# Edge attention of a graph layer: queries expanded by two fp32r products instead of three bf16 ones, position rows in four small slots, a ring of 36 steps

## The chip, the cores and the metric
One core of a Trainium2 chip runs the whole program. The metric is the device time in microseconds (us) of one launch. TensorE is called PE here, VectorE DVE, ScalarE ACT, GpSimd POOL and SyncE SP, as in the profile.

## The reference, cut to what matters
3,125 nodes of 256 numbers, 53,125 edges sorted by their target `dst`, 8 heads of 32. All is float32.

```python
xn = layernorm(x)
q, k, v = (xn @ W_qkv + b_qkv) split by head              # 3125 x 8 x 32 each
scores = einsum("ehd,ehd->eh", k[src], q[dst]) / sqrt(32)
probs = softmax of scores over the edges of one dst
message = segment_sum(v[src] * probs, dst)
x = x + concat([xn, message]) @ W_out + b_out + linear_attention(xn)
x = x + mixture_of_experts(layernorm(x))                  # top 1 of 8, capacity, two products
```

## The kernel before
**Three stages, one after the other.** `project_stage` (0 to about 150 us) norms x, makes q, k and v, writes the rows of k and v to a table in HBM (`kv_tab`), keeps q in SBUF and builds the tables of the edges. `edge_stage` (about 154 to 816 us) does the attention over the edges. `late_stage` (from 816 us on) does the output product and the experts.

**Steps, batches, chunks.** 128 edges are one step; a step has edges of one window of 128 targets only. There are 440 steps. Four steps are a batch (`BS`, 110 batches) and four batches a chunk (`CH` = 16 steps, 28 chunks). Each engine runs its own written-out list of iterations, `body(at)`, with `at.first` from 0 to 116; engines meet at semaphores alone. "Phase" is `at.first` mod 4.

**The way of batch b.**
- POOL: four indirect DMAs (L878), one per step, gather 128 rows of `kv_tab` (2 KB each) into the ring `kv`, which has 40 steps, that is 10 batches. The gather of batch g waits until batch g - 10 has been weighted.
- DVE: `one_hot` (L1021) compares `rel_wide`, the position of each edge in its window spread over all partitions, with the partition's number. The result `hotT` is bf16, has 8 slots, and is made two iterations ahead.
- PE: `expand` (L1162) makes the q row of each edge as a product of `hotT` with the window's q. q is held in three bf16 parts (`q3`), so a step takes three products of 128x128 with 128x256, a batch twelve. The window's place is a register. Iteration i expands batch i + 1 into the one `ps_q`.
- DVE: `multiply` (L1103, kv x ps_q) and `score` (L1111) in iteration b.
- Once a chunk, in phases 0 and 1: the running maxima and the exponentials. PE `turn_scores` (L1172), DVE `sweep` (L1056 on), PE `turn_ends` and `carry_columns`, DVE `run_rows`, `shift` (L1081 to L1095), ACT `take_rise`, `take_exp`, `take_probs`, `take_factor`, PE `turn_back`.
- Six iterations after its expansion: DVE `weight` (L1040), ACT `take_hot` (L954) and `take_sums` (L958). In the next one PE `add_up`: per step a product in fp32 (L1213) into one of three PSUM banks and a tiny product that opens the next bank (L1217, the "mark"), which waits for ACT's `flush` (L964) of the step before.

PE and ACT run this order in one iteration:

```python
# PE                                        # ACT
[phase 0: turn_scores]                      [mixes]
4 x add_up, turn_hot after the second       [phase 1: take_rise]
[phase 3: load_steps: 16 registers]         4 x flush
[phase 0: carry_columns]                    [phase 1: take_exp, take_probs, take_factor]
[phase 1: turn_back, spread_rise]           take_hot, take_sums
expand(batch i + 1)                         [phase 2: load_table: 16 registers]
[mixes]
```

DVE: `rescale` (once a chunk), `weight`, `sweep` (phase 0), `shift` (phase 1), `multiply`, `run_rows` (phase 0), `score`, `one_hot` of batch i + 2.

"Mixes" are small products of the linear attention in iterations 0 to 4, handed from PE to ACT and back. POOL's batch 6 waits for the last of them (`mix_act`, L910), since their weights lie in the ring until then. Positions come to `rel_wide` by SP: 28 loads of a chunk (512 KB each), two slots.

Of the kernel before, what the change touches and what calls it, by code (L numbers as in the profile page):

```python
# [6 lines left out]
F32R = mybir.dt.float32r  # L7
# [6 lines left out]
P = 128  # L14
# [7 lines left out]
RING = 40  # L22
# [107 lines left out]
def gps_layer(nc, x, src, dst, W_qkv, b_qkv, W_out, b_out, Wq, bq, Wk, bk, Wv, bv, Wfc, bfc,  # L130
# [4 lines left out]
    with top:  # L135
# [25 lines left out]
        with ExitStack() as first:  # L161
            sb, _, _ = allocators(nc, first)
            tile = 3 * D // 2
            t["q3"] = sb("q3", [P, z.NB * tile + 1])[:, :].bitcast(BF16)
# [34 lines left out]
def project_stage(nc, z, t, x, src, dst, W_qkv, b_qkv, W_out, b_out, Wq, bq, Wk, bk, Wv, bv, Wfc, bfc,  # L199
# [13 lines left out]
    with ExitStack() as st:  # L213
# [19 lines left out]
        q_rest = sb("q_rest", [P, 2, D])  # L233
# [56 lines left out]
        kv_ready, q_left, q_split, gram_done = (sem("kv_ready"), sem("q_left"),  # L290
                                                        sem("q_split"), sem("gram_done"))
# [8 lines left out]
        with nc.Block() as block:  # L300
            @block.gpsimd
            def _(pool):
# [61 lines left out]
                for n in range(NB):  # L364
# [9 lines left out]
                    low = [t["q3"][:, (3 * n + m) * D:(3 * n + m + 1) * D] for m in range(3)]  # L374
# [66 lines left out]
            def _(act):  # L441
# [28 lines left out]
                for n in range(NB):  # L470
                    if n == 1:
                        load_mix()
                    if n + 1 < NB:
# [3 lines left out]
                    act.activation(t["q3"][:, 3 * n * D:(3 * n + 1) * D].rearrange("p (a h c) -> p a h c", a=2, c=DH),  # L477
                                   heads[:, :, :, 0:DH], ACT.Copy)
# [18 lines left out]
            def _(dve):  # L497
# [82 lines left out]
                def seams():  # L580
# [22 lines left out]
                    c.add(dve.tensor_scalar(t["node_bank"][:, 0:SPAD], window[:, :], float(16 * 3 * D), None, ALU.mult))  # L603
# [33 lines left out]
                for n in range(NB):  # L637
# [8 lines left out]
                    if n >= 2:  # L646
                        dve.wait_ge(q_split, 2 * (n - 1))
                    dve.tensor_tensor(q_rest[:, n % 2, :].rearrange("p (a h c) -> p a h c", a=2, c=DH),
                                      heads[:, :, :, 0:DH],
                                      t["q3"][:, 3 * n * D:(3 * n + 1) * D].rearrange("p (a h c) -> p a h c", a=2, c=DH),  # L650
                                      ALU.subtract).then_inc(q_left, 1)
# [121 lines left out]
def edge_stage(nc, z, t, kv_tab, rel_rows):  # L773
# [11 lines left out]
    with ExitStack() as st:  # L785
        sb, ps, sem = allocators(nc, st)
        kv = t["kv"]
        rel_wide = sb("rel_wide", [P, 2, CH * P], BF16)
        hotT = sb("hotT", [P, HOTS, BS * P], BF16)
        hot = sb("hot", [P, 2, BS * P])  # L790
        prod = sb("prod", [P, BS, D])
# [4 lines left out]
        below = ex = sb("below_top", [P, P])  # L796
        probs = sb("probs", [P, 2, CH, H])
# [3 lines left out]
        picked = sb("picked", [P, 2, CH])  # L801
# [27 lines left out]
        bias_col = sb("bias_col", [P, KD])  # L829

        landed = [sem(f"landed{r}") for r in range(BODY)]
        rel_in = [sem(f"rel_in{r}") for r in range(2)]
        issued = t["issued"]
        hotT_ready, hot_turned, hot_ready = sem("hotT_ready"), sem("hot_turned"), sem("hot_ready")
# [29 lines left out]
        with nc.Block() as block:  # L864
# [20 lines left out]
            @block.sync  # L885
            def _(sp):
                def load_rel(at, chunk):
                    start = at.chunk(CH, CH * chunk)
                    rows_of = rel_rows[start:start + CH, :] if at.i is None else rel_rows[bass.ds(start, CH), :]
                    slot = (at.first // BC + chunk) % 2  # L890
                    sp.dma_start(rel_wide[:, slot, :], rows_of.rearrange("s e -> (s e)").partition_broadcast(P))\
                        .then_inc(rel_in[slot], 16)

                for n in range(2):
                    load_rel(At(None, 0), n)

                def body(at):
                    chunk = at.first // BC
                    if at.first % BC == 1 and chunk + 2 < CJ:
                        sp.wait_ge(hotT_ready, at.chunk(BC, BC))  # L900
                        load_rel(at, 2)

                over(sp, body)
# [1163 lines left out]
```

## Time and profile before

| | |
|---|---|
| median of 3 runs | 1137.81 us (1132.15 to 1140.0) |
| the profiled execution, its own time | 1138.17 us |
| its span, first to last instruction | 1136.4 us, mean clock of TensorE 0.936 |
| PE busy / DVE / ACT / POOL, share of the span | 85% / 69% / 42% / 55% |
| edge stage | first gather at 154.81, last gather at 758.09, last multiply at 775.30 us |

Times in rows are us from the start of the span; the profiled execution took 1.8 us more than its span. A row of the timeline gives start, duration, engine, line, operation, tiles and shape, the count of merged instructions and, in brackets, the idle time of the engine just before it with what ended it.

### The profile page before, as it was taken

To read this page: it belongs to the slowest core of one execution; us is meant where nothing else is said; L and a number is where in the kernel's file an instruction comes from. 1 tells how busy PE (TensorE), PEld (TensorE's weight loads), DVE (VectorE), ACT (ScalarE), POOL (GpSimd) and SP (SyncE) were. 2 spreads that over 40 slices of the span, in tenths; PEclk is the share of its full clock that TensorE was granted. 3 is DMA by queue.
4 is the path that set the end of the run, shared out by engine and by line. 5 is a ranking of instruction groups with operands and counts; after the bars stand their busy time and mean duration, and the time that the engine had idled before them with its cause. 6 is when DMAs were issued, how large, how long until landed. Compare 5 with 4: busy or idle time off the path is not lost. (4 is left out here: it accounts for less than half of the span.)

```text
span 1136.4 us, 22680 instructions
## 1 busy us (share of the span) xinstructions
PE 966.4 (85%) x5840; PEld 714.4 (63%) x5840; DVE 789.5 (69%) x1582; ACT 480.2 (42%) x1195; POOL 623.3 (55%) x653
## 2 busy tenths in 40 slices
PE   3888938888989888988989889888899739999995
PEld 2665715566656665665666656656577518888885
DVE  4436325888878887888787878885256737887784
ACT  1322301444444444444343434444413347776672
POOL 4522346777777777777777777750124542222332
PEclk9999968999999999999998999998699959999998
DMA  6443587777777777777777777750167322554430
GB/s 208 151 105 128 173 254 205 217 217 209 222 215 215 217 227 213 214 213 225 214 213 218 222 214 212 218 155 1 51 190 238 120 95 82 134 151 131 121 81 2
DMA packets 94392, 195.69 MB, mean 172 GB/s; under 512 B 18501, under 2 KB 49919, under 8 KB 94276
## 3 DMA queue, kind: packets, MB, share of 16 engines
q0 software_dynamic: 41200, 120.02, 37.8%
q1 hardware_dynamic: 50522, 71.83, 19.7%
q10 hardware_dynamic: 2554, 2.38, 0.6%
q8 instruction: 62, 1.02, 0.4%
q14 instruction: 54, 0.44, 0.1%
HBM read 169.28 MB, written 28.66 MB: 174 GB/s over the span
## 5 line engine op out<-in xcount | busy, mean ns | idle before, releaser
L878 POOL DMA_INDIRECT kv<-kv_tab,src_step x440 | 465.7, 1058 | 150.0 <-issue 133.1
L964 ACT ACTIVATE xacc<-ps_acc x441 | 172.4, 391 | 326.1 <-PE ps_acc L1217 234.1
L1213 PE MATMUL ps_acc<-weighted,hot 128*128 128x264 f32 x880 | 300.3, 449 | 9.5 <-DVE ps_acc L1033 2.4
L1162 PE MATMUL ps_q<-q,hotT 128*128 x1320 | 193.8, 290 | 68.4 <-issue 30.1
L1162 PEld LDWEIGHTS ps_q<-q,hotT 128*128 128x128 bf16 x1320 | 127.3, 100 | 117.0 <-issue 77.9
L1213 PEld LDWEIGHTS ps_acc<-weighted,hot 128*128 128x128 f32 x880 | 141.3, 202 | 58.8 <-issue 38.5
L1103 DVE TENSOR_TENSOR prod<-kv,ps_q 128x1024 f32<-128x1024 f32 x110 | 133.8, 1216 | 30.4 <-issue 14.9
L1040 DVE TENSOR_TENSOR weighted<-kv,probs 128x1024 f32<-128x1024 f32 x110 | 133.9, 1217 | 16.4 <-PE ps_acc L1217 8.5
L1624 POOL DMA_INDIRECT out_dram<-yb,token x32 | 53.1, 1658 | 153.1 <-DVE yb L1900 152.8
L1111 DVE TENSOR_REDUCE scores<-prod 128x32 f32<-128x1024 f32 x110 | 133.2, 1211 | 2.9
L1217 PE MATMUL ps_acc<-ident 128*128 128x2 bf16 x440 | 74.9, 170 | 1.7 <-ACT xacc L964 0.9
L2013 PE MATMUL ps_y<-w_hi,hid_hi 128*128 128x256 f32 x256 | 72.7, 284 | 0.3 <-DVE w_lo L1876 0.3
L1217 PEld LDWEIGHTS ps_acc<-ident 128*128 128x128 bf16 x440 | 44.3, 101 | 44.4 <-issue 28.1
L2013 PE MATMUL ps_y<-w_hi,hid_lo 128*128 128x256 f32 x256 | 72.1, 281 | 0.0
L2013 PE MATMUL ps_y<-w_lo,hid_hi 128*128 128x256 f32 x256 | 72.0, 281 | 0.0
L713 PE MATMUL ps_qkv<-w_part,xnT_now 128*128 128x384 f32 x300 | 69.4, 368 | 0.0
L954 ACT ACTIVATE hot<-ps_hot 128x512 f32<-128x512 bf16 x110 | 65.3, 594 | 1.8 <-PE ps_acc L1217 1.0
L1908 DVE TENSOR_TENSOR hid_lo<-hid,hid_hi 128x512 fp32r<-128x512 f32 x64 | 44.1, 689 | 23.0 <-ACT hid_hi L1712 23.0
L1056 DVE TENSOR_TENSOR_SCAN fwd<-pen,ps_acc 128x128 f32<-128x128 bf16 x28 | 11.8, 421 | 65.8 <-PE ps_acc L1172 65.8
L713 PEld LDWEIGHTS ps_qkv<-w_part,xnT_now 128*128 128x128 f32 x300 | 53.3, 199 | 4.6 <-issue 4.6
L2013 PE MATMUL ps_h<-xbT_hi,w_hi 128*128 128x490 f32 x128 | 52.9, 413 | 2.1 <-DVE xbT_lo L1864 2.1
L1710 ACT ACTIVATE hid<-ps_h,b1T 128x489 f32<-128x489 f32 x64 | 43.0, 672 | 19.0 <-PE ps_h L2013 15.4
(318 smaller groups left out, 1606.2 us busy)
## 6 DMA issues: line engine op xcount, KB each, us to landing
w_raw<-in_L_ffn_w_dram SPq DMA_DIRECT2D x16, 1024.0 KB, 5.4
rel_wide<-rel_rows SPq DMA_DIRECT2D x28, 512.0 KB, 5.8
kv<-kv_tab,src_step POOLq DMA_INDIRECT x440, 3.9
xnT_rows<-xnT_now SPq DMA_DIRECT2D x25, 256.0 KB, 2.3
kv_tab<-kv SPq DMA_DIRECT2D x25, 256.0 KB, 2.1
hid_hi<-xnT_rows SPq DMA_DIRECT2D x25, 256.0 KB, 3.5
x_buf<-kv SPq DMA_DIRECT2D x8, 520.0 KB, 7.5
xb<-x_buf SPq DMA_DIRECT2D x8, 520.0 KB, 5.2
```

The source lines that it names most:

```text
L713: pe.matmul(ps_qkv[:, n % 2, a, 0:W3], xnT_now[:, n % 3, x_part * KD + k, :], w_parts[w_part][:, k, a * W3:(a + 1) * W3], start=(x_part + ...
L878: pool.indirect_dma_start(kv[:, BS * g % RING + m, :], None, kv_tab, bass.IndirectOffsetOnAxis(ap=t["src_step"][:, column:column + 1], axi ...
L954: act.activation(hot[:, g % 2, :], turned_hot, ACT.Copy).then_inc(hot_ready, 1)
L964: act.activation(t["acc"][:, tile, :], ps_acc[:, bank, 0:W], ACT.Copy).then_inc(flushed, 1)
L1040: dve.tensor_tensor(weighted[:, g % 2, :, :].rearrange("p s (h c) -> p s h c", c=DH + 1)[:, :, :, 0:DH], values(ring(g)), probs[:, g // BC ...
L1103: dve.tensor_tensor(by_head(prod[:, :, :]), keys(ring(g)), by_head(ps_q[:, :, :]), ALU.mult)\
L1111: dve.tensor_reduce(scores[:, g // BC % 2, g % BC * BS * H:(g % BC + 1) * BS * H] .rearrange("p (s h) -> p s h", h=H), by_head(prod[:, :, ...
L1162: last = pe.matmul(ps_q[:, m, :], hotT[:, g % HOTS, m * P:(m + 1) * P], t["q3"][:, bass.ds((steps[m] >> 4) + part * D, D)], start=(part == ...
L1213: pe.matmul(ps_acc[:, bass.ds(bank, 1), 0:W], hot[:, (at.first - SUM) % 2, m * P:(m + 1) * P], weighted[:, (at.first - SUM) % 2, m, :], st ...
L1217: pe.matmul(ps_acc[:, bass.ds(fresh, 1), W:W + 2], t["ident16"][:, :], t["ident16"][:, 0:2], start=True, stop=True, skip_group_check=True) ...
L1624: pool.indirect_dma_start(out, bass.IndirectOffsetOnAxis(ap=token[:, e % 2, q:q + 1], axis=0), yb[:, e % 2, q, :], None, bounds_check=N - ...
L2013: last = pe.matmul(out_ps, a, b, start=(n == 0), stop=(n == len(passes) - 1))
```

## The change
- q is kept as two parts in fp32r (`q2`): ACT writes the rounded part, DVE the rest of the subtraction straight into the second. POOL's two operations per tile in the project stage (L376, L378) and the buffer `q_rest` are gone.
- `expand` does two products per step, eight a batch, with an fp32r copy of the one-hot matrix, `hotR`. ACT makes that copy (`copy_one_hot`, 128x512, bf16 to fp32r) for batch i + 1 near the start of its iteration i, before `take_rise` and the flushes. `hotR` has one slot, so the copy waits until PE has expanded the batch before.
- The ring `kv` has 36 steps (9 batches).
- `rel_wide` has four slots of one batch; SP issues 110 loads of 128 KB, each four batches ahead.
- `below_top` now shares `fwd`, `picked` shares `wide`, `probs` and `bias_col` lie in an unused tile of `acc`. `sweep` waits for `back_turned` of the chunk before; `shift` no longer does.

```diff
-RING = 40
+RING = 36
@@ project_stage, POOL, per tile of 128 nodes
-                    pool.wait_ge(q_left, n + 1)
-                    pool.tensor_copy(low[1], q_rest[:, n % 2, :]).then_inc(q_split, 1)
-                    pool.wait_ge(q_split, 2 * n + 1)
-                    pool.tensor_tensor(low[2], q_rest[:, n % 2, :], low[1], ALU.subtract).then_inc(q_split, 1)
@@ project_stage, ACT and DVE
+                    act.activation(q_part(n, 0), heads[:, :, :, 0:DH], ACT.Copy)
+                    dve.tensor_tensor(q_part(n, 1), heads[:, :, :, 0:DH], q_part(n, 0), ALU.subtract).then_inc(q_left, 1)
@@ edge_stage
-        rel_wide = sb("rel_wide", [P, 2, CH * P], BF16)
+        rel_wide = sb("rel_wide", [P, BC, BS * P], BF16)
+        hotR = sb("hotR", [P, 1, BS * P], F32R)
-        below = ex = sb("below_top", [P, P])
+        below = ex = fwd
-        picked = sb("picked", [P, 2, CH])
+        picked = wide
@@ SP
+                for g in range(BC):
+                    load_rel(g)
+                def body(at):
+                    g = at.first
+                    if g + BC < BATCHES:
+                        sp.wait_ge(hotT_ready, g + 1)
+                        load_rel(g + BC)
@@ ACT
+                def copy_one_hot(g):
+                    act.wait_ge(hotT_ready, g + 1)
+                    if g >= 1:
+                        act.wait_ge(q_ready, g)
+                    act.activation(hotR[:, 0, :], hotT[:, g % HOTS, :], ACT.Copy).then_inc(hotR_ready, 1)
@@ ACT body, after mixes and before take_rise and the flushes
+                    if first + 1 < BATCHES:
+                        copy_one_hot(first + 1)
@@ DVE
+                    dve.wait_ge(rel_in[g % BC], 16 * (g // BC + 1))
                     if g >= HOTS:
                         dve.wait_ge(hot_turned, at.batch(1, 1 - HOTS))
+                        dve.wait_ge(hotR_ready, at.batch(1, 1 - HOTS))
@@ PE expand
-                    pe.wait_ge(hotT_ready, at.batch(1, 1))
+                    pe.wait_ge(hotR_ready, at.batch(1, 1))
                     if g:
                         pe.wait_ge(prod_done, at.batch())
                     for m in range(BS):
-                        for part in range(3):
-                            last = pe.matmul(ps_q[:, m, :], hotT[:, g % HOTS, m * P:(m + 1) * P],
-                                             t["q3"][:, bass.ds((steps[m] >> 4) + part * D, D)],
-                                             start=(part == 0), stop=(part == 2))
+                        for part in range(2):
+                            last = pe.matmul(ps_q[:, m, :], hotR[:, 0, m * P:(m + 1) * P],
+                                             t["q2"][:, bass.ds((steps[m] >> 4) + part * D, D)],
+                                             start=(part == 0), stop=(part == 1))
```

## Rows read from the trace of the kernel before

**Rows 1.** Stretches of the edge stage: length, busy time (count) of PE, PEld, DVE, ACT, POOL; PEclk, DMA, GB/s
```profile
188.20:342.60 154.40, 134.60 (x855) 94.39 (x856) 128.06 (x199) 64.39 (x191) 120.38 (x112) 0.95 0.73 213
342.60:560.80 218.20, 194.44 (x1241) 134.77 (x1240) 180.51 (x274) 96.55 (x285) 169.36 (x160) 0.96 0.75 218
560.80:758.00 197.20, 175.06 (x1097) 120.73 (x1097) 160.25 (x247) 85.52 (x253) 151.99 (x143) 0.95 0.73 213
607.50:620.00 12.50, 12.18 (x53) 8.56 (x54) 7.12 (x17) 2.75 (x8) 9.57 (x10) 0.59 0.72 199
```
**Rows 2.** Timeline of POOL: first gathers of batches 6 and 34, the late wait, the last gather
```profile
188.18 0.95 POOL L878 DMA_INDIRECT kv<-kv_tab,src_step  x1 [3.33 <-ACT out_bias L910]
...
342.68 0.94 POOL L878 DMA_INDIRECT kv<-kv_tab,src_step  x1 [0.30 <-issue]
...
730.85 0.94 POOL L878 DMA_INDIRECT kv<-kv_tab,src_step  x1 [2.03 <-DVE weighted L1040]
...
758.09 0.95 POOL L878 DMA_INDIRECT kv<-kv_tab,src_step  x1 [0.30 <-issue]
```
**Rows 3.** Timeline of DVE: the multiply of batches 6, 34, 80, 84, 92, 95, 96, 106, 109
```profile
199.17 1.22 DVE L1103 TENSOR_TENSOR prod<-kv,ps_q 128x1024 f32<-128x1024 f32 x1 [0.20 <-PE ps_q L1162]
352.52 1.22 DVE L1103 TENSOR_TENSOR prod<-kv,ps_q 128x1024 f32<-128x1024 f32 x1 [0.44 <-PE ps_q L1162]
610.92 1.21 DVE L1103 TENSOR_TENSOR prod<-kv,ps_q 128x1024 f32<-128x1024 f32 x1
637.24 1.21 DVE L1103 TENSOR_TENSOR prod<-kv,ps_q 128x1024 f32<-128x1024 f32 x1
681.68 1.21 DVE L1103 TENSOR_TENSOR prod<-kv,ps_q 128x1024 f32<-128x1024 f32 x1
696.03 1.22 DVE L1103 TENSOR_TENSOR prod<-kv,ps_q 128x1024 f32<-128x1024 f32 x1
703.46 1.22 DVE L1103 TENSOR_TENSOR prod<-kv,ps_q 128x1024 f32<-128x1024 f32 x1
757.14 1.22 DVE L1103 TENSOR_TENSOR prod<-kv,ps_q 128x1024 f32<-128x1024 f32 x1 [0.17 <-PE ps_q L1162]
775.30 1.21 DVE L1103 TENSOR_TENSOR prod<-kv,ps_q 128x1024 f32<-128x1024 f32 x1
```
**Rows 4.** Timeline of PE in the chunk from 681 us: three expansions, what follows, the wait after load_steps
```profile
684.59 1.48 PE L1162 MATMUL ps_q<-q,hotT 128*128 x12
685.91 0.61 PE L1213 MATMUL ps_acc<-weighted,hot 128*128 128x264 f32 x2
...
689.82 1.60 PE L1162 MATMUL ps_q<-q,hotT 128*128 x12
691.46 0.71 PE L1213 MATMUL ps_acc<-weighted,hot 128*128 128x264 f32 x2
...
700.50 1.86 PE L1162 MATMUL ps_q<-q,hotT 128*128 x12 [1.52 <-issue]
702.21 0.30 PE L1172 MATMUL ps_acc<-ident,scores 128*128 128x128 f32 x1
```
**Rows 5.** The chain that ended last: one stretch of fp32r products of 128x128 with 128x256
```profile
1018.98 11.40 PE ps_y L2013 x96
```
**Rows 6.** Timeline of ACT, same chunk: flush, take_hot, exp
```profile
688.89 0.30 ACT L968 ACTIVATE below_top<-below_top 128x128 f32<-128x128 f32 x1
...
694.26 0.59 ACT L954 ACTIVATE hot<-ps_hot 128x512 f32<-128x512 bf16 x1
...
696.05 0.39 ACT L964 ACTIVATE xacc<-ps_acc  x1 [1.05 <-issue]
```
**Rows 7.** Weight loads by line and form, 200 to 760 us, then 14 to 150 us
```profile
L1162 PEld LDWEIGHTS ps_q<-q,hotT 128*128 128x128 bf16 x1201 | 114.8, 99 | 88.8 <-issue 53.1
...
L713 PEld LDWEIGHTS ps_qkv<-w_part,xnT_now 128*128 128x128 f32 x300 | 53.3, 199 | 4.6 <-issue 4.6
```

**Rows 8.** Waits in 400 to 750 us: who waited for whom, us in total, times, longest
```profile
DVE fwd L1056 <- PE ps_acc L1172: 41.1, 16, 3.3
```

More of the change, by code:

```diff
@@ L162, in gps_layer @@
             sb, _, _ = allocators(nc, first)
-            tile = 3 * D // 2
-            t["q3"] = sb("q3", [P, z.NB * tile + 1])[:, :].bitcast(BF16)
+            t["q2"] = sb("q2", [P, z.NB * 2 * D + 1], F32R)
             t["src_step"] = sb("src_step", [P, z.SPAD], I32)
@@ L289, in project_stage, with q_part @@
         xnT_high, w_high, w_ready = sem("xnT_high"), sem("w_high"), sem("w_ready")
-        kv_ready, q_left, q_split, gram_done = (sem("kv_ready"), sem("q_left"),
-                                                        sem("q_split"), sem("gram_done"))
+        kv_ready, q_left, gram_done = sem("kv_ready"), sem("q_left"), sem("gram_done")
+        def q_part(n, part):
+            return t["q2"][:, (2 * n + part) * D:(2 * n + part + 1) * D].rearrange("p (a h c) -> p a h c", a=2, c=DH)
         rows_sent = [sem(f"rows_sent{r}") for r in range(3)]
@@ L373, in _ @@
                         roots({1: 3, 4: 4, 8: 5}[n])
-                    low = [t["q3"][:, (3 * n + m) * D:(3 * n + m + 1) * D] for m in range(3)]
-                    pool.wait_ge(q_left, n + 1)
-                    pool.tensor_copy(low[1], q_rest[:, n % 2, :]).then_inc(q_split, 1)
-                    pool.wait_ge(q_split, 2 * n + 1)
-                    pool.tensor_tensor(low[2], q_rest[:, n % 2, :], low[1], ALU.subtract).then_inc(q_split, 1)
                 pool.wait_ge(rstd_ready, len(parts))
@@ L602, in seams @@
                                                    in1=is_open[0:1, 0:SPAD:CH], op0=ALU.add, op1=ALU.mult))
-                    c.add(dve.tensor_scalar(t["node_bank"][:, 0:SPAD], window[:, :], float(16 * 3 * D), None, ALU.mult))
+                    c.add(dve.tensor_scalar(t["node_bank"][:, 0:SPAD], window[:, :], float(16 * 2 * D), None, ALU.mult))
                     for a in range(2):
@@ L828, in edge_stage @@
         gate_bias = ps_q[0:1, 2, 0:X]
-        bias_col = sb("bias_col", [P, KD])
+        bias_col = t["acc"][:, NB + 1, 2 * CH * H:2 * CH * H + KD]
         landed = [sem(f"landed{r}") for r in range(BODY)]
-        rel_in = [sem(f"rel_in{r}") for r in range(2)]
+        rel_in = [sem(f"rel_in{r}") for r in range(BC)]
         issued = t["issued"]
-        hotT_ready, hot_turned, hot_ready = sem("hotT_ready"), sem("hot_turned"), sem("hot_ready")
+        hotT_ready, hot_turned, hot_ready, hotR_ready = (sem("hotT_ready"), sem("hot_turned"), sem("hot_ready"),
+                                                         sem("hotR_ready"))
         q_ready, prod_done, score_done = sem("q_ready"), sem("prod_done"), sem("score_done")
@@ L886, in _, with load_rel @@
             def _(sp):
[L887 to L895, printed above, removed]
+                def load_rel(g):
+                    sp.dma_start(rel_wide[:, g % BC, :],
+                                 rel_rows[BS * g:BS * (g + 1), :].rearrange("s e -> (s e)").partition_broadcast(P))\
+                        .then_inc(rel_in[g % BC], 16)
+                for g in range(BC):
+                    load_rel(g)
                 def body(at):
[L898 to L901, printed above, removed]
+                    g = at.first
+                    if g + BC < BATCHES:
+                        sp.wait_ge(hotT_ready, g + 1)
+                        load_rel(g + BC)
                 over(sp, body)
@@ L1007, in body @@
                         mixes[first]()
+                copy_one_hot(0)
                 over(act, body)
@@ L1055, in sweep @@
                     dve.wait_ge(scores_turned, at.chunk())
+                    if at.first >= 2 * BC:
+                        dve.wait_ge(back_turned, at.chunk(1, -1))
                     dve.tensor_tensor_scan(fwd[:, :], pens(at, "pen"), turned_scores, -BIG, ALU.add, ALU.max)\
```

17 lines of the change are left out of this document (3 added, 14 removed).

## The prediction
> **What bounds the kernel now.** The change touches the edge stage above all, so I read that stage alone, in this order. First the stretches of the stage [rows 1]: PE is busy in 87 to 89% of each, DVE in 81 to 83%, and POOL in 77 to 78% by its own time. That does not say which one sets the end, since POOL also spends 0.30 us between any two gathers, which no row counts as busy. So, second, the pace of the two sides, taken from start times.
>
> The gather side: from the first gather of batch 6 (188.18) to that of batch 34 (342.68) are 28 batches, 5.52 us each; from there to the last gather of batch 109 (758.09) are 303 gathers, 415.4 us less one wait of 2.03 (1.73 above the usual gap), 5.46 us per batch [rows 2]. A chunk of four batches thus takes 21.8 to 22.1 us.
>
> The PE/DVE side: the multiply of batch 6 starts at 199.17, that of batch 34 at 352.52, that of 106 at 757.14 [rows 3]. That is 5.48 us per batch in the first part (21.9 per chunk) and 5.62 in the second (22.48 per chunk). So in the first part the multiplies follow the gathers, and in the second they fall behind. Batch 34 is multiplied 4.2 us after its last gather has ended (348.33 = 342.68 plus the batch's 5.65), batch 109 16.3 us after 759.04, its last gather's end [rows 2, 3]. **The whole gap is 12.1 us.** No speed-up of PE, DVE or ACT in this stage can bring more than that, as POOL's instructions are not touched.
>
> Third, what holds the PE/DVE side back. In a chunk at the full clock (batch 92 to 96) it takes 21.78 us [rows 3], which is the gather pace. The second part's mean is 0.70 above it. These are the stretches in which the clock granted to TensorE is 1.2 instead of 2.4 GHz: the mean of the three stretches is 0.95, so about 54 of 570 us lie at the lower level, and the chunk around 607 to 620 us (clock 0.59, 10.2 us at the lower level) takes 26.32 us instead of 21.78 [rows 1, 3]. So 1 us at the lower level costs 0.44 us there, and 0.35 on average (18 chunks x 0.70 = 12.6 us for 36 of such us).
>
> Fourth, where in the chunk PE is ahead of the rest: before every `sweep` DVE waits for PE's `turn_scores`, 41.1 us in 16 times, 2.6 us each [rows 8]. PE comes late because after its last mark it first loads 16 registers (1.52 us idle) and then expands [rows 4].
>
> **The expansion.** From the first product of an expansion to the next instruction's start PE takes 1.32, 1.64 and 1.71 us, mean 1.56 for twelve products, 0.130 each [rows 4]. The trace has no product of a bf16-made fp32r matrix with a register address. Bounds: from below the stream of fp32r products of the same shape, 11.40 / 96 = 0.119 each [rows 5], eight are 0.95; from above one weight load after the other, 0.188 to 0.199 each for such a form [rows 7], eight are 1.5 to 1.6. I take 8 x 0.130 = 1.04, since both the stream and the present expansion are nearer to it, and each product keeps its register work. That saves 0.52 us per batch (0 to 0.61).
>
> Where it counts. (a) Phases 3 to 0: the chain mark, load_steps, expansion, `turn_scores`, `sweep` is all PE with DVE waiting [rows 4, 8]: 0.52 saved. (b) Phase 0 to 1: `shift` follows on DVE after `weight` without a wait, so the multiply of phase 1 gains nothing. (c) Phase 1 to 2: the multiply waits for PE's expansion, which waits for `turn_back`, which waits for ACT's exp (688.89) [rows 6]. (d) Phase 2 to 3: the multiply of batch 95 starts with no wait (696.03) [rows 3]: DVE sets it, 0 saved.
>
> **The copy on ACT.** 128x512 to fp32r: nearest is `take_hot`, 0.59 us for as many elements from PSUM [rows 6]; bounds 0.4 to 0.7 us. ACT is 42 to 44% busy [rows 1], but the copy stands at a bad place: it waits for the end of PE's expansion, and behind it in ACT's queue stand `take_rise` and four flushes, for which PE's marks wait, and at the end `take_exp` and `take_hot`. In phases 2 and 0 the first flush, now done during PE's expansion, moves to about 0.6 us after it; PE's second mark comes 1.1 us after it (0.54 per add, the mark itself 0.03 behind), and flushes run 0.74 apart. That fits with about 0.3 us to spare: 0, and up to 0.3 per iteration if the copy takes 0.9. In phase 1 `take_rise` (two operations, 0.64) follows the copy: expansion ends at 685.5 and is seen at 685.7, copy to 686.3, rise to 686.9, flushes at 686.9, 687.7, 688.4, 689.1, exp at 689.43 instead of 688.89: +0.54, which eats (c). In phase 3 ACT's own register load (1.05 us idle [rows 6]) comes ahead of the copy: first flush at 696.9 instead of 696.05, last mark about 0.25 later. This takes half of (a).
>
> Sum per chunk at the full clock: -0.52 (a), 0 (b), +0.54 - 0.52 (c), 0 (d), +0.25 for the last mark of phase 3: **-0.25, 21.78 becomes 21.53.** With the same 0.70 for the lower clock it is 22.23; the gather pace of 21.8 to 22.1 lies just below.
>
> **The rule that speaks against it.** Loads of the bf16 one-hot take 99 ns, those of fp32r-shaped operands 199 [rows 7]. The Trainium skill (TensorE: Matmul & The Clock Gate, "Weight-path perf modes") says the fast weight load is for 128 weights of a type that is not FP32, and the trace agrees. If loads were not hidden behind products, an expansion would stay at 1.5 us. The fp32r stream at 0.119 each [rows 5] says that they are hidden; the case is a rival below.
>
> **The other edits.** Ring of 36: POOL then waits for batch g - 9 to be weighted. In the first part it has room: batch 34 is gathered at 342.68, and batch 25 was weighted soon after the multiply of batch 30 or 31, 9 us before. In the second part POOL would wait a batch earlier, but there it is ahead by 12 us and its gathers are not awaited: 0; it costs only if POOL is the bound and a multiply is over 9 us late. Position rows: 110 loads instead of 28 are 82 more issues on SP, which has nothing else in the stage; each is issued four batches (22 us) ahead of its use and 128 KB can't take longer than a chunk's 512 KB: 0. The new wait on `hotR_ready` in `one_hot` is for a copy made six iterations before: 0. Shared homes: `sweep`'s new wait is for the chunk before, three iterations old: 0.
>
> Mixes (iterations 0 to 4): POOL's batch 6 stands 3.33 us for them [rows 2]. Now each expansion there waits for ACT's mix copies and then for the one-hot copy, +1 to 1.2 us in three iterations, less 0.5 each for the shorter expansion; the expansions of batches 0 and 1 start earlier, since the first position rows are a quarter as large and eight products at the low clock end about 0.9 sooner, and the expansion of batch 4 waits for the multiply of batch 3 either way. 0, bounds -0.5 and +2, which would go straight into the end.
>
> Project stage: PE sets it there, POOL's two operations per tile lie beside it, and the stage ends with SP's stores; 0 (bounds -0.5, +0.5). Late stage: untouched.
>
> **Sum.** First part, batches 6 to 34, gather-bound: 0. Second part: 18 chunks x (22.48 - 22.23) = 4.5 us less. 1138.2 (the profiled execution's own time, 0.4 above the median) - 4.5 = **1133.7 us**.
>
> **Rivals.**
> 1. *The gathers set the pace all through.* If the copy's delays are covered, each chunk falls under 21.8 and the whole gap goes: 1138.2 - 12.1 = 1126.1. For it: the full-clock chunk is already at the gather pace, and multiplies of the first part show that the two sides couple closely. Against it: the lower clock stays.
> 2. *The clock falls more often (slower than before).* PE issues a third fewer products in its expansions; its rest between marks and expansion stays. The mechanism is in the trace: at 607 to 620 us the clock was at the lower level right after the idle register load of phase 3. Place: phases 3 and 0 of each chunk. Price: 0.40 us per us at the lower level. The gain of 4.5 is gone at 11 more such us (mean clock 0.943 instead of 0.953); with twice as much as before (54 more) it costs 21: 1155. Against it: in the first part PE also had time to spare and the clock was not lower than in the second, 0.95 against 0.96 and 0.95 [rows 1].
> 3. *The expansion doesn't get cheaper, or the copy is dear.* Loads set eight products (1.5 us), or the copy takes 1 us: then (a) brings 0.06 and the flush delays remain, a full-clock chunk takes 21.78 - 0.06 + (0.54 - 0.06) + 0.25 = 22.45, with 0.70 23.15. Against 22.48 over 18 chunks and 21.9 over 7 that is +12 and +9: 1159. For it: the load times; against it: the stream of fp32r products.
>
> **Chances.** Forecast 0.45, rival 1 0.22, rival 2 0.20, rival 3 0.13. The range takes in rival 1 with half a per cent for the scatter of single medians below it, and most of rival 2: 1122 to 1155. A measurement of this kernel can tell about 1%, 11 us. Faster by over 1% (under 1126.4) is most of rival 1 and a small part of the forecast's spread, 0.22; slower by over 1% (over 1149) half of rival 2 and most of rival 3, 0.21; the rest 0.57.
>
> **What would show it.** The expansion, eight products in 1.0 to 1.1 us; the copy, about 0.6 us on ACT, in phase 1 straight ahead of `take_rise`; exp half a us later against the expansion before it; DVE's wait ahead of `sweep` down from 2.6 to about 2.3 us; the multiply of batch 109 at 770.8, the last gather near 758, and so a lag of 12 instead of 16 us. The forecast is wrong if the mean clock of the stage leaves 0.94 to 0.96, if the last gather itself moves by more than 3 us, or if PE waits at its second mark in every iteration.

## The result: slower by 2.9%, and the profile after

| | before | after |
|---|---|---|
| median, same chip | 1134.98 us (4 runs) | 1165.89 us (4 runs, 1161.81 to 1171.64) |
| ratio to before, 95% interval | | 1.0289 [1.0251, 1.0327] |
| the profiled execution, its own time | 1138.17 | 1171.64, span 1169.9 |
| first gather of batch 6 | 188.18 | 196.95 |
| last gather | 758.09 | 792.50 |
| multiply of batch 6 / 109 | 199.17 / 775.30 | 207.25 / 804.87 |

The forecast was 1133.7 with a range to 1155, so the time lies outside it, on the slower side. A second measurement of the same kernel beside the last experiments gave 1.023 [1.0192, 1.0268].

Where it went, by start times: the multiply of batch 109 starts 29.6 us later. 8.1 of them are there at batch 6 already, and 21.5 are added over the 103 batches between. The gathers (the first of batch 6, then the last of all):

```profile
196.95 0.94 POOL L870 DMA_INDIRECT kv<-kv_tab,src_step  x1 [13.20 <-ACT out_bias L900]
...
792.50 1.06 POOL L870 DMA_INDIRECT kv<-kv_tab,src_step  x1 [0.30 <-issue]
```

The multiplies of batch 6, of one chunk in phase 2 to the next, and of batches 106 and 109 on DVE, which answer to [rows 3]:

```profile
207.25 1.21 DVE L1104 TENSOR_TENSOR prod<-kv,ps_q 128x1024 f32<-128x1024 f32 x1
...
671.63 1.22 DVE L1104 TENSOR_TENSOR prod<-kv,ps_q 128x1024 f32<-128x1024 f32 x1
...
693.80 1.21 DVE L1104 TENSOR_TENSOR prod<-kv,ps_q 128x1024 f32<-128x1024 f32 x1
...
787.89 1.22 DVE L1104 TENSOR_TENSOR prod<-kv,ps_q 128x1024 f32<-128x1024 f32 x1
...
804.87 1.21 DVE L1104 TENSOR_TENSOR prod<-kv,ps_q 128x1024 f32<-128x1024 f32 x1
```

From 6 to 106 it is 23.23 per chunk, where before had 22.32. The chunk from 671.63 to 693.80 takes 22.17 where before's took 21.78. The gathers no longer run ahead either: their mean is 5.74 per batch (595.55 us over 415 gathers), against 5.49 before, because POOL waits for `weighted`. The stretches, with the start of the edge stage ahead of those of [rows 1] (length, busy PE, PEld, DVE, ACT, POOL; PEclk, DMA, GB/s):

```profile
150.00:166.00 16.00, 5.86 (x18) 2.79 (x19) 4.24 (x8) 1.94 (x5) 9.40 (x10) 0.50 0.69 215
166.00:188.00 22.00, 19.52 (x52) 12.71 (x52) 7.59 (x10) 2.08 (x5) 13.49 (x15) 0.50 0.70 208
188.20:342.60 154.40, 129.22 (x694) 94.66 (x694) 117.56 (x184) 74.85 (x199) 109.47 (x106) 0.89 0.68 200
342.60:560.80 218.20, 185.02 (x1035) 132.89 (x1036) 172.62 (x261) 116.49 (x313) 147.89 (x150) 0.93 0.71 203
560.80:758.00 197.20, 166.55 (x937) 119.42 (x936) 156.58 (x239) 104.04 (x278) 136.50 (x138) 0.93 0.72 206
```

PE is less busy than before in all three last rows, and its clock is 0.89 to 0.93 instead of 0.95 to 0.96. By the same reckoning as in the prediction (twice the missing share) that is 92 us at the lower level instead of 54. The other executions of the changed kernel say the same: its ten run from 1154 to 1172 us, the shortest four at a mean clock of 0.925 to 0.928, the longest two at 0.908 and 0.909. What is waited for from 200 to 790 us (sum, times, longest):

```profile
ACT hotR L950 <- PE ps_q L1163: 135.4, 102, 5.8
...
PEld ps_acc L1218 <- issue: 82.4, 160, 1.4
...
POOL kv L870 <- DVE weighted L1039: 56.5, 31, 3.8
DVE fwd L1057 <- PE ps_acc L1173: 50.9, 25, 2.7
```

DVE still waits ahead of `sweep`, 2.0 us each time where [rows 8] have 2.6. New are ACT's wait ahead of the copy for the end of PE's expansion, PE's wait ahead of its marks, and POOL's for `weighted`. Before, PE waited 0.5 us at all its marks of 200 to 750 us together; now it is 28.1 (the groups by line, 200 to 750 us; busy, mean ns of one | idle before, releaser):

```profile
L1163 PEld LDWEIGHTS ps_q<-q,hotR 128*128 128x128 f32 x760 | 109.6, 200 | 48.0 <-issue 46.4
...
L950 ACT ACTIVATE hotR<-hotT 128x512 fp32r<-128x512 bf16 x95 | 59.8, 630 | 126.5 <-PE ps_q L1163 126.5
...
L1218 PE MATMUL ps_acc<-ident 128*128 128x2 bf16 x371 | 64.6, 174 | 28.1 <-ACT xacc L960 21.2 <-issue 4.1
```

The first two of these rows answer to [rows 7] and to the price of the copy: a load takes 200 ns, the copy 630 ns.

**How the copy gets into PE's way.** PE at the expansions that follow phases 1 (670.39), 2 (674.97) and 0 (686.63), with the adds and second marks behind two of them, to be laid beside [rows 4]:

```profile
670.39 1.20 PE L1163 MATMUL ps_q<-q,hotR 128*128 x8
671.46 0.71 PE L1214 MATMUL ps_acc<-weighted,hot 128*128 128x264 f32 x2
...
672.94 0.17 PE L1218 MATMUL ps_acc<-ident 128*128 128x2 bf16 x1 [0.21 <-issue]
...
674.97 1.34 PE L1163 MATMUL ps_q<-q,hotR 128*128 x8
...
686.63 1.20 PE L1163 MATMUL ps_q<-q,hotR 128*128 x8
687.66 0.60 PE L1214 MATMUL ps_acc<-weighted,hot 128*128 128x264 f32 x2
...
689.84 0.17 PE L1218 MATMUL ps_acc<-ident 128*128 128x2 bf16 x1 [1.01 <-ACT xacc L960]
```

ACT over the same stretch, to be laid beside [rows 6]:

```profile
671.14 0.26 ACT L954 ACTIVATE weighted<-xacc 128x32 f32<-128x32 f32 x1
671.68 0.63 ACT L950 ACTIVATE hotR<-hotT 128x512 fp32r<-128x512 bf16 x1 [0.28 <-PE ps_q L1163]
672.22 0.37 ACT L960 ACTIVATE xacc<-ps_acc  x1
...
687.92 0.63 ACT L950 ACTIVATE hotR<-hotT 128x512 fp32r<-128x512 bf16 x1 [1.36 <-PE ps_q L1163]
688.46 0.28 ACT L928 ACTIVATE rise<-run_f,run_b 8x1 f32<-8x1 f32 x1
688.77 0.30 ACT L930 ACTIVATE rises<-ident,rise 8x8 f32<-8x8 f32 x1
689.10 0.39 ACT L960 ACTIVATE xacc<-ps_acc  x1
```

After phase 1 the expansion begins at 670.39. ACT is free at 671.4 and waits. The copy starts at 671.68, the first flush behind it at 672.22, which is 0.76 after PE began its adds. The second mark needs that flush *done*: it starts at 672.94, 0.72 behind the flush's start. So it comes 1.48 after the first add; before, it came 1.10 after it (697.24 - 696.14 in phase 3, the same in phases 2 and 0). In phase 1 it is worse, since `take_rise` stands between: expansion over at 687.66, copy 687.92, rise, flush only at 689.10, mark at 689.84, 2.18 after the first add instead of 1.00. Over the four phases (2, 3, 0, 1) the second marks are late by 0.38, 0.31, 0.19 and 1.18, 2.06 us a chunk in all. The first add and the second mark of phase 3 in the kernel before:

```profile
696.14 0.71 PE L1213 MATMUL ps_acc<-weighted,hot 128*128 128x264 f32 x2
...
697.24 0.17 PE L1217 MATMUL ps_acc<-ident 128*128 128x2 bf16 x1
```

The expansions are cheaper, as forecast in kind: 1.39, 1.21, 1.03 and 1.13 from their start to that of the next instruction, mean 1.19, where the four of before have 1.64 (the fourth, at 694.25, is not among [rows 4] and takes 1.89). That is 1.80 saved a chunk. What the next expansion waits for is the last mark of a group, and there the phases differ more. From the first add to the start of the fourth mark, in this chunk:

| phase | before | after | more |
|---|---|---|---|
| 2 | 691.46 to 693.98: 2.52 | 671.46 to 674.71: 3.25 | 0.73 |
| 3 | 696.14 to 698.81: 2.67 | 676.36 to 679.28: 2.92 | 0.25 |
| 0 | 702.53 to 705.23: 2.70 | 682.55 to 685.54: 2.99 | 0.29 |
| 1 | 685.91 to 688.70: 2.79 | 687.66 to 691.34: 3.68 | 0.89 |

The fourth marks of phases 2 and 3, before and after:

```profile
693.98 0.17 PE L1217 MATMUL ps_acc<-ident 128*128 128x2 bf16 x1
...
698.81 0.17 PE L1217 MATMUL ps_acc<-ident 128*128 128x2 bf16 x1
```
```profile
674.71 0.17 PE L1218 MATMUL ps_acc<-ident 128*128 128x2 bf16 x1
...
679.28 0.17 PE L1218 MATMUL ps_acc<-ident 128*128 128x2 bf16 x1
```

All four groups take 2.15 us more (10.69 and 12.84). Less the 1.80 saved that is +0.35, about the 0.39 by which the chunk grew. One chunk is a small sample. As medians over all groups of 200 to 750 us that lie at the full clock level, phase 1 is 1.23 longer, phases 2, 3 and 0 are 0.39, 0.35 and 0.29 longer, 2.26 in all, and the expansions save 1.77.

### The profile page after: what moved, and what is told of

Its sections match the earlier page's. It is cut to its first block and busy times, and to the rows that moved or that the text cites. A ratio compares the mean times of both kernels' runs of the same rounds, so it can differ in the third digit from the quotient of the medians.

```text
span 1169.9 us, 21692 instructions
## 1 busy us (share of the span) xinstructions
PE 973.9 (83%) x5400; PEld 733.8 (63%) x5400; DVE 788.4 (67%) x1582; ACT 548.3 (47%) x1305; POOL 570.0 (49%) x603
## 5 line engine op out<-in xcount | busy, mean ns | idle before, releaser
L870 POOL DMA_INDIRECT kv<-kv_tab,src_step x440 | 442.9, 1007 | 284.5 <-issue 214.9
L1214 PE MATMUL ps_acc<-weighted,hot 128*128 128x264 f32 x880 | 312.1, 469 | 5.3 <-DVE ps_acc L1032 2.3
L1163 PE MATMUL ps_q<-q,hotR 128*128 x880 | 152.4, 320 | 71.5 <-issue 44.3
L1214 PEld LDWEIGHTS ps_acc<-weighted,hot 128*128 128x128 f32 x880 | 147.1, 209 | 53.9 <-issue 25.7
L1163 PEld LDWEIGHTS ps_q<-q,hotR 128*128 128x128 f32 x880 | 128.8, 203 | 81.2 <-issue 79.4
L1039 DVE TENSOR_TENSOR weighted<-kv,xacc 128x1024 f32<-128x1024 f32 x110 | 134.2, 1220 | 47.2 <-ACT xacc L972 36.9
L950 ACT ACTIVATE hotR<-hotT 128x512 fp32r<-128x512 bf16 x110 | 69.2, 629 | 154.7 <-PE ps_q L1163 138.5
```

The lines of the kernel that those rows point to most:

```text
L870: pool.indirect_dma_start(kv[:, BS * g % RING + m, :], None, kv_tab, bass.IndirectOffsetOnAxis(ap=t["src_step"][:, column:column + 1], axi ...
L950: act.activation(hotR[:, 0, :], hotT[:, g % HOTS, :], ACT.Copy).then_inc(hotR_ready, 1)
L1039: dve.tensor_tensor(weighted[:, g % 2, :, :].rearrange("p s (h c) -> p s h c", c=DH + 1)[:, :, :, 0:DH], values(ring(g)), probs[:, g // BC ...
L1163: last = pe.matmul(ps_q[:, m, :], hotR[:, 0, m * P:(m + 1) * P], t["q2"][:, bass.ds((steps[m] >> 4) + part * D, D)], start=(part == 0), st ...
L1214: pe.matmul(ps_acc[:, bass.ds(bank, 1), 0:W], hot[:, (at.first - SUM) % 2, m * P:(m + 1) * P], weighted[:, (at.first - SUM) % 2, m, :], st ...
```

## The experiments

Three causes were to be told apart. The copy: its place in ACT's queue keeps PE's marks waiting. The clock: fewer products and more waits, so PE's clock falls more often. The other edits: ring, position rows, shared homes. A fourth theory speaks of what is left when PE is quick enough: that the gathers then set the pace.

Times are medians; ratios are to the kernel before on the same chip. "Lower" is the time of 188 to 760 us at the lower clock level; pace is the mean of 25 chunks, batches 6 to 106. Both, and the gather of batch 6, are from one profiled execution of each kernel. Where 24 chunks are named, they run from batch 8 to batch 104.

| kernel | median us | ratio [95%] | gather of batch 6 | pace | lower, us |
|---|---|---|---|---|---|
| before | 1134.98 | 1 | 188.2 | 22.32 | 54 |
| changed | 1165.89 | 1.0289 [1.0251, 1.0327] | 197.0 | 23.23 | 92 |
| changed, again | 1159.45 | 1.0230 [1.0192, 1.0268] | 196.5 | 23.39 | 99 |
| rest_only | 1134.74 | 1.0012 [0.9975, 1.0049] | 185.9 | 22.25 | 51 |
| rest_copy | 1184.07 | 1.0414 [1.0376, 1.0452] | 198.0 | 23.81 | 34 |
| one_copy | 1127.99 | 0.9918 [0.9889, 0.9948] | 184.8 | 21.98 | 85 |
| copy_later | 1133.38 | 0.9991 [0.9956, 1.0026] | 196.5 | 21.81 | 78 |
| copy_first | 1167.43 | 1.0288 [1.0247, 1.0330] | 189.1 | 23.13 | 88 |
| copy_first, again | 1160.82 | 1.0235 [1.0207, 1.0262] | 186.5 | 23.11 | 82 |
| both | 1127.47 | 0.9936 [0.9906, 0.9966] | 186.3 | 21.88 | 75 |
| two_slots32 | 1138.69 | 1.0038 [1.0014, 1.0061] | 193.2 | 22.25 | 85 |
| after_fill | 1144.48 | 1.0072 [1.0036, 1.0108] | 198.0 | 22.33 | 28 |
| before_fill | 1122.33 | 0.9894 [0.9851, 0.9937] | 186.3 | 21.88 | 9 |
| both_fill | 1124.37 | 0.9919 [0.9893, 0.9945] | 187.1 | 21.99 | 58 |

**rest_only.** The changed kernel with the three bf16 products back and without the copy: ring, position rows and shared homes alone are left. Against the kernel before, in short:

```diff
-RING = 40
+RING = 36
...
-        rel_wide = sb("rel_wide", [P, 2, CH * P], BF16)
+        rel_wide = sb("rel_wide", [P, BC, BS * P], BF16)
...
```


> The kernel before with the ring of 36, the four small position slots and the shared homes, but with its three bf16 products and no copy. Theory A (the one-hot copy ahead of ACT's flushes costs it all) and theory B (the clock falls more often since the expansion streams less) both expect 1135, within 4 us of before. A rival C, that the shorter ring or the smaller loads hold the gathers back, expects 1145 or more, with POOL waiting for the weighting over 20 us in the stage.

1134.74, and every number beside those of before. These edits of the edge stage are free, to within 0.5%. (The project stage is that of before here; in the changed kernel the first gather starts at 153.86 instead of 154.81, so its edit costs nothing either.)

**rest_copy.** The same, and ACT's copy with its waits is back; nobody reads the copy's numbers, PE still does the three bf16 products, but waits for it.

```diff
+                    if first + 1 < BATCHES:
+                        copy_one_hot(first + 1)
...
-                    pe.wait_ge(hotT_ready, at.batch(1, 1))
+                    pe.wait_ge(hotR_ready, at.batch(1, 1))
```


> As rest_only, and ACT makes the fp32r copy at its place and PE's expansion waits for it, but still takes three bf16 products from the bf16 matrix, so the copy is read by nobody. Theory A: four adds of a batch stretch by about 0.5 us (2.15 us per chunk in the changed kernel) with no gain against it, and the start is late by 8 us or more: 1135 + 25 x 2.0 + 8 = about 1190, at least 1170. Theory B: the array streams as much as before, so the clock stays at 0.93 or more and the time is within 10 us of before, 1145.

1184.07, 49 us above rest_only. The copy, its place and its waits cost more than the whole loss. The clock can't be the reason here: at 34 us it is at the lower level for less time than in before, and 15 of 24 chunks lie wholly at the full level and still take 23.53 on average. ACT's wait is there in full (200 to 750 us):

```profile
ACT hotR L960 <- PE ps_q L1173: 155.5, 93, 6.4
```

With the two products put in (the changed kernel) 1.25% comes back, 14 to 18 us (21 to 25 by the changed kernel's second measurement).

**one_copy.** The changed kernel with the copy made once, for batch 0: all later batches expand from that matrix, so their q rows are those of other edges.

```diff
-                    if first + 1 < BATCHES:
-                        copy_one_hot(first + 1)
...
-                    pe.wait_ge(hotR_ready, at.batch(1, 1))
+                    pe.wait_ge(hotT_ready, at.batch(1, 1))
+                    pe.wait_ge(hotR_ready, 1)
```


> The changed kernel with the fp32r copy made once, for batch 0, and used by all expansions (so q rows of all later batches are those of wrong edges): eight fp32r products a batch, nothing in ACT's queue. Theory A: under before, since 0.43 us per expansion are saved and nothing is paid: at the gathers' pace, 1122 to 1128. Theory B: the clock is the cost, so it stays above before, 1145 or more, with a mean clock under 0.92.

1127.99. Two products without the copy are faster than before by 0.8%, though the clock is at the lower level for 85 us. This is near rival 1 of the prediction (1126.1): the last gather starts at 756.8, and DVE waits for gathers.

**copy_later.** From iteration 7 on the copy stands between the second and third flush instead of ahead of the first.

```diff
-                    if first + 1 < BATCHES:
+                    if first < SUM and first + 1 < BATCHES:
                         copy_one_hot(first + 1)
...
+                            if m == 1 and first + 1 < BATCHES:
+                                copy_one_hot(first + 1)
```


> The changed kernel with the copy between the second and the third flush of ACT's iteration (from iteration 7 on), nothing left out. Theory A: the second mark no longer waits for the copy; the 2.15 us per chunk fall to about 0.5, 1165 - 25 x 1.6 x 0.6 = about 1140, the start stays 8 us late. Theory B: no change, 1160 to 1168.

1133.38. The same copies, the same products, 3% off. The waits ahead of the marks fall to 0.2 us in 200 to 750. The clock is still at the lower level for 78 us, and the pace is 21.81, that of the gathers: the last multiply starts 4.6 us after the last gather starts, where before has 17.2 and the changed kernel 12.4. So the place of the copy is what the loss per chunk hangs on; with the copy out of the way the lower clock costs nothing that shows.

**copy_first.** In iterations 0 to 4 the copy stands ahead of the mixes.

```diff
-                    if first in mixes and first < SUM:
-                        mixes[first]()
                     if first + 1 < BATCHES:
                         copy_one_hot(first + 1)
+                    if first in mixes and first < SUM:
+                        mixes[first]()
```


> The changed kernel with one swap: ACT makes the one-hot copy ahead of its mix copies instead of behind them (iterations 0 to 4). Theory A (the late start comes from expansions that wait for mix copies they don't need): the gather of batch 6 starts 6 to 9 us earlier (196.95 back to 188 to 191) and, as nothing else changes, the time falls by as much, 1157 to 1160. Rival: the late start is only the lower clock of that stretch and has its own cause: within 2 us of 1165.9.

In the changed kernel four expansions of the start each wait for the copy, and the first three of them run at the lower clock, 2.07 each:

```profile
165.74 2.07 PE L1163 MATMUL ps_q<-q,hotR 128*128 x8 [1.52 <-ACT hotR L950]
...
175.13 2.07 PE L1163 MATMUL ps_q<-q,hotR 128*128 x8 [1.32 <-ACT hotR L950]
...
184.37 2.07 PE L1163 MATMUL ps_q<-q,hotR 128*128 x8 [1.16 <-ACT hotR L950]
...
189.47 1.33 PE L1163 MATMUL ps_q<-q,hotR 128*128 x8 [1.33 <-ACT hotR L950]
```

Those three are 9.4 and 9.2 apart, where before's are 4.6 apart: the same work at half the clock, and with the waits. With the copy first the clock is up from 168 us on (with one fall of 3.4 us later), and batch 6 is gathered 7.9 us earlier:

```profile
166.00:188.00 22.00, 18.43 (x76) 13.13 (x74) 8.60 (x11) 4.75 (x9) 14.21 (x15) 0.88 0.74 221
```
```profile
189.06 0.94 POOL L870 DMA_INDIRECT kv<-kv_tab,src_step  x1 [4.59 <-ACT out_bias L900]
```

The median didn't follow: 1167.43. So I measured it again beside the changed kernel.

> The changed kernel once more, beside copy_first on the same chip, as its yardstick: 1162 to 1170.

> copy_first once more: its profile starts batch 6 of the gathers 7.9 us earlier than the changed kernel's, and its median didn't fall. Theory A (what the start gains is kept to the end): in more rounds 4 to 9 us under after_again. Rival E (PE and ACT are the bound from there on and the earlier start is given back): within 2 us of it.

1160.82 beside 1159.45. The start is 10 us earlier in this profile too, and the medians differ by 1.4 us the other way. The profiled executions don't stand for the medians here: they are copy_first's fastest in both measurements (1162.28 and 1154.74) and the changed kernel's slowest (1171.64 and 1171.58), and in them the earlier start is kept to the last multiply (794.72 instead of 804.87). In the medians no gain is left.

**both.** Both moves together.

> copy_later and copy_first together. If the two costs add: 1133.4 - 8 = 1125 to 1127, faster than before. Rival: with the gathers as the bound now, an earlier start of batch 6 is lost behind something else: 1131 to 1134.

1127.47, 5.9 below copy_later (by the ratios 0.55%, 6.2 us). The profiles show 10.2 us between the two at the gather of batch 6; 2.6 of them are there at the very first gather (157.19 and 154.55), which neither move touches. So most of what the start gains seems to be kept where the gathers set the pace, but the intervals of the two kernels overlap.

**two_slots32.** `hotR` has two slots and the copy keeps its old place; it needn't wait for the expansion before it. The ring is cut to 32 steps, to make the room.

```diff
-RING = 36
+RING = 32
...
-        hotR = sb("hotR", [P, 1, BS * P], F32R)
+        hotR = sb("hotR", [P, 2, BS * P], F32R)
...
-                    if g >= 1:
-                        act.wait_ge(q_ready, g)
-                    act.activation(hotR[:, 0, :], hotT[:, g % HOTS, :], ACT.Copy).then_inc(hotR_ready, 1)
+                    if g >= 2:
+                        act.wait_ge(q_ready, g - 1)
+                    act.activation(hotR[:, g % 2, :], hotT[:, g % HOTS, :], ACT.Copy).then_inc(hotR_ready, 1)
...
```


> Two slots of hotR, so that the copy at its old place ahead of the flushes needn't wait for the end of the expansion before it; the ring is cut to 32 steps to make the room. Sharper form of theory A (the wait for the expansion's end ahead of the flushes is what costs, not the 0.63 us of the copy's own work): 1127 to 1138, unless the shorter ring now holds back POOL. Rival (the copy's own work ahead of the flushes costs as much wherever it starts): 1155 or more, with the marks still waiting for the flushes.

1138.69, in spite of the shorter ring and of 85 us at the lower level. PE in phase 2:

```profile
645.70 0.71 PE L1214 MATMUL ps_acc<-weighted,hot 128*128 128x264 f32 x2
...
646.80 0.17 PE L1218 MATMUL ps_acc<-ident 128*128 128x2 bf16 x1
```

The second mark follows 1.10 behind the first add again. What is waited for now (200 to 750 us):

```profile
POOL kv L870 <- issue: 119.8, 393, 0.3
...
DVE prod L1104 <- issue: 60.3, 37, 4.0
ACT hotR L950 <- DVE hotT L1020: 59.1, 44, 3.7
...
PE ps_q L1163 <- DVE prod L1104: 43.2, 27, 3.2
```

ACT waits for DVE's one-hot, PE for DVE's multiply, the multiply itself for nothing that a semaphore shows, and POOL is held up beyond its 0.30 per gather only once, for 1.2 us. The last multiply starts 4.7 us after the last gather starts, as in copy_later. So the gathers are the bound. PE does not wait for a flush. So it is the wait for the expansion's end, ahead of the copy, that costs 21 to 27 us; the copy's 0.63 us of work at the same place cost 5 at most (against copy_later; the gathers of this run are themselves slower, 5.58 us a batch instead of 5.47, and why is not shown).

**after_fill and before_fill.** Eight bf16 products of 128x128 with 128x384 into a PSUM place that nobody reads, ahead of PE's register load in phase 3, in the changed kernel and in the one before.

```diff
                     if ph == BC - 1 and first + 1 < TIMES:
+                        for _ in range(8):
+                            pe.matmul(ps_m[:, P:4 * P].rearrange("p (a c) -> p a c", a=3), t["ident16"][:, :], wide_rows,
+                                      start=True, stop=True, skip_group_check=True)
                         load_steps(first + 1)
```


> The changed kernel with eight more products of 128x128 with 128x384 (bf16, result unused, into a free part of a bank) ahead of each register load of phase 3, so that PE's array works while its sequencer loads. Theory D: the clock's falls are the part of the slow pace that the flush chain does not explain, some 0.4 us per us at the lower level: 92 us at the lower level in the stage go to under 40, and 15 to 20 us are gained, 1146 to 1151. Rival: the falls cost PE time only where it waits anyway, 1160 or more.

> The same fill in the kernel before. Theory D: 54 us at the lower level mostly go, the multiplies keep up with the gathers, and at most the gap of 12 us is gained: 1123 to 1128. Rival: no change, 1132 to 1136.

The last two stretches of after_fill:

```profile
342.60:560.80 218.20, 194.86 (x1154) 136.45 (x1153) 178.89 (x277) 119.96 (x321) 158.29 (x156) 0.98 0.75 212
560.80:758.00 197.20, 176.51 (x1040) 123.30 (x1041) 161.42 (x245) 107.95 (x290) 143.49 (x143) 0.98 0.75 214
```

1144.48, 15 to 21 below the changed kernel (its two medians). The start isn't mended (198.0), the marks still wait (25.5 us in 200 to 750), but the clock stays up, and a chunk at the full level, 21 of 24 here, takes 22.12 on average. The kernel before gains too: 1122.33, with one fall of 3.4 us after 200 us and 23 of 24 chunks at the full level, 21.80 on average. Filled against filled the change still costs 1.0072 / 0.9894 = 1.018, some 20 us: of these 11.7 are the start and 25 x 0.45 = 11 the pace. So the clock explains a part of the 25 to 31 us, and the copy stands without it. The price of the lower level comes out as the prediction had it: 64 us less of it shortened the 25 chunks by 22.5, 0.35 each.

**both_fill.** Both moves and the filling products.

> Both moves of the copy and the eight filling products together. In 'both' the multiplies already follow the gathers, so theory G (the gathers are the bound there, about 5.49 us per batch) expects little from a clock that stays up: 1124 to 1128. The theory that the clock alone still costs (75 us at the lower level in 'both') expects 1118 or less.

1124.37, 3 below both. Filling brings little where the gathers are the bound; PE then waits for the multiplies (31.3 us in 200 to 750), and the clock still falls, 58 us. Both this and before_fill beat the two kernels of the case. Their intervals overlap, and the simpler one is the old kernel with eight small products a chunk.

## Why the prediction was wrong

**The step that failed** is the copy on ACT, in phases 2 and 0: "the first flush ... moves to about 0.6 us after it; PE's second mark comes 1.1 us after it ... That fits with about 0.3 us to spare: 0". The first half came true: 0.76 after the expansion's end. The comparison was made with the start of the flush, and the mark needs its end and a hand-over: 0.72 from the flush's start to the mark's. With that, 0.76 + 0.72 is 1.48 and not under 1.10. In place of 0 the two groups are 0.73 and 0.29 longer in the chunk above (0.39 and 0.29 as medians).

Phases 1 and 3 were forecast nearly right. Counted from the end of the expansion, phase 1 had the flush at +1.4 and exp at +3.9 (686.9 and 689.43, against 685.5); measured are +1.44 and +3.96 (689.10 and 691.62, against 687.66). The +0.54 of the sum is this delay, 0.95, less the 0.41 by which the expansion ahead of it is shorter. In phase 3 the last mark was to be 0.25 late, and is. So the forecast charged the copy with 0.95 + 0.25 = 1.20 a chunk, and it cost 2.15. By the medians it is 2.26: 0.68 in phases 2 and 0 instead of 0, 1.23 in phase 1 instead of 0.95, 0.35 in phase 3 instead of 0.25. On the other side it credited the expansions with 0.52 + 0.41 + 0.52, and 0 in (d), 1.45; all of 1.80 came back, as PE is the bound in every phase. A full-clock chunk of 21.53 was forecast, and the one shown took 22.17.

Two more terms were off, the start and the lower clock, both below. All three things that the prediction named as signs of its being wrong are there: the stage's clock at 0.89 to 0.93, the last gather 34 us later, and PE waiting at its second mark. That the multiplies end 11 us after the last gather's end, near the 12 of the forecast, is luck: both are late.

**The expansion.** 1.04 forecast, 1.19 measured (all four phases), and the saving of 0.52 is 0.45. That was the right mechanism at about its size. The weight loads of 200 ns stay hidden: eight of them end to end would be 1.6. The Trainium skill (TensorE: Matmul & The Clock Gate, "Weight-path perf modes") keeps the fast weight load to types that are not FP32. The trace agrees for this fp32r form (200 ns beside 99).

**The copy's own length** was right: 0.59 taken, 0.63 measured. It is not the cost: two_slots32 has it in the same place and pays little for it. What costs is that ACT waits, with the flushes queued behind it. The Trainium skill (TensorE: Matmul & The Clock Gate, "Architectural detail: the array is 16× 32×32, not 1× 128×128") calls ScalarE's queue strictly first in, first out. The trace agrees: no flush starts ahead of the copy in these rows.

**The start.** "0, bounds -0.5 and +2" measured +8.8 at the gather of batch 6. The waits of 1.2 to 1.5 us had been forecast. Left out was the clock: here PE stays at 1.2 GHz over 166 to 188 us (row 0.50, before 1.00), so its work there takes twice as long. copy_first takes away waits and lower clock together. copy_later has the same waits of 1.2 to 1.5 us, and its clock over 166 to 188 us is 0.68; from the first gather to that of batch 6 it takes 39.3 us, the changed kernel 43.1, copy_first 34.6 and before 33.4. So neither the waits alone nor the clock alone is the whole delay, and the waits don't always keep the clock down. How much of this is in the end is not settled. Between copy_later and both it is about 6 us; copy_first gained nothing on the changed kernel (1.5 and 1.4 us slower). The profiles don't show what takes it back, but the clock of all executions gives an estimate. copy_first's median is about 0.005 lower in both measurements (0.910 against 0.915, 0.920 against 0.925), though its start alone, 17 us less at the lower level, should put it 0.007 higher. That leaves some 28 us more at the lower level elsewhere, and at 0.35 each they are worth 10 us, as much as is missing. Why the clock would fall more there is not shown.

**The lower clock.** "With the same 0.70" was rival 2's place, and rival 2 came about in part: 38 us more at the lower level, not 54. With the 0.35 per us of the prediction that is 13 us over the 25 chunks, and 25 x 0.39 = 10 is the copy; the sum, 23, is the 22.7 measured (25 x 0.91). Rival 2's reason, a third fewer products in the expansions, is borne out. rest_copy and the changed kernel have the same copy and the same waits, and twelve and eight products: 34 and 92 us at the lower level, 0.942 and 0.915 as medians of the mean clocks of all their executions (0.925 in the second measurement). Without the copy it is the same: rest_only with twelve products has 51 us and 0.940, one_copy with eight 85 us and 0.921. But it gives its loss only where PE is the bound: one_copy, copy_later and both run at the gather's pace with as much time at the lower level. The Trainium skill (TensorE: Matmul & The Clock Gate, "What's actually happening") says that activity releases the throttle. after_fill and before_fill agree: with eight more products a chunk the time at the lower level goes from 92 to 28 and from 54 to 9 us.

**The other edits**, all at 0: right for ring, position rows and shared homes (rest_only, 1.0012); the project stage, by its first gather, is 0.95 us earlier. **Rival 1**, a gather-bound kernel at 1126, was real and was lost only by where the copy stands: both measures 1127.47. **Rival 3** had the right side and size, 1159, for a wrong reason: neither was the expansion dear nor the copy 1 us long.

## What to carry to other kernels

A helper instruction on an in-order engine is priced by what it waits for and by what stands behind it, and only then by its own length: write down for each instruction behind it when it would end, add the hand-over to the engine that waits (0.35 us here from ACT's end to PE's start), and compare that with when the other engine is ready. If a buffer's release is what it waits for, a second slot or a place one instruction after the work that others need is worth more than a faster instruction. And when a saving leaves TensorE fewer products, look at its clock: a few products into an unused place, put beside an idle stretch, were worth 1.1% to the old kernel, more than this change brought in any form tried.

## What the runs showed of the hardware

- From the start of a 0.39 us flush on ACT to the start of the product that waits for it are 0.72 to 0.74 us, 0.35 of it hand-over. ACT's next flush waits for the end of the same flush and starts with that product, so flushes follow each other at 0.73 to 0.75 us.
- At the start of the edge stage, in the changed kernel, whose expansions waited 1.2 to 1.5 us each for the copy, TensorE's clock was at 1.2 GHz until 188 us; in copy_first, without these waits, until 168 us. With the same waits copy_later had it up for some 8 us of 166 to 188 us.
- PE's load of 16 registers leaves the array idle for 1.5 to 1.8 us. Eight products of 128x384 ahead of it left one of the old kernel's 12 falls of the clock between 200 and 760 us: ratio 0.9894.
- Time at the lower level cost about 0.35 us each in the kernel before and in the changed one, where PE is the bound. 78 us of it in copy_later left that kernel at the pace of the gathers.
- With twelve bf16 products an expansion the mean clock was 0.940 (rest_only) and 0.942 (rest_copy), with eight fp32r ones 0.921 (one_copy, copy_later) and 0.910 to 0.928 in the other kernels without filling products.
